# Attention loop: the first group of weighted values of each pair of slots issued behind the round's last scores

### What is the reference?

```python
def _L0_attn_b_ref(x, attn_qkvw, attn_qkvb, attn_ow, attn_ob):
    HEADS = 32
    B, S, H = x.shape                      # (2, 512, 512)
    hd = H // HEADS                        # 16
    qkv = (x @ attn_qkvw + attn_qkvb).reshape(B, S, 3, HEADS, hd)
    q, k, v = (jnp.transpose(qkv[:, :, i], (0, 2, 1, 3)) for i in range(3))
    scores = jnp.einsum('bhqd,bhkd->bhqk', q, k) * (1.0 / np.sqrt(hd))
    probs = jax.nn.softmax(scores, axis=-1)
    ctx = jnp.einsum('bhqk,bhkd->bhqd', probs, v)
    ctx = jnp.transpose(ctx, (0, 2, 1, 3)).reshape(B, S, H)
    return ctx @ attn_ow + attn_ob
...
x = x + _L0_attn_a_ref(_layernorm(x), ...)   # gate, top-k pruning, up, down
x = x + _L0_ffn_ref(_layernorm(x), ...)      # dequantized feed-forward
x = x + _L0_attn_b_ref(_layernorm(x), ...)
x = x + _L0_ffn_ref(_layernorm(x), ...)
```

### What was edited?

`weigh(k)` of a group with k % 4 == 0 (the first of each pair of slots) is issued behind `scores(t + 1, 1)` and `scores_t(e + 1)` of the same round instead of ahead of them. The other three groups of a pair keep their place. No instruction is added or removed, and the waits inside the functions are the same.

```diff
@@ -1700,11 +1700,14 @@
                         pe.wait_ge(max_done, 2 * STEPS)
                         pe.wait_ge(cx_lo, HB)
                     project_out(0, (t - 128) // 4, range(HB)).then_inc(o_full, 1)
-                if e >= CH:
-                    weigh((e - 4) // 2)
+                k = (e - 4) // 2
+                if e >= CH and k % 4 != 0:
+                    weigh(k)
                 if t < STEPS:
                     scores(t + 1, 1)
                 scores_t(e + 1)
+                if e >= CH and k % 4 == 0:
+                    weigh(k)
                 if e < CH:
                     qkv_unit(1, 8 + e + 1)
             for k in range(2):
```

### What did one profiled run look like?

The page is one execution under the profiler, slowest core; times in us unless marked ns, Lnnn a source line. Parts: engine busy times, 40 slices in busy tenths (PEclk is TensorE's granted clock), DMA queues, the critical chain, the costliest instruction groups (busy, mean ns, idle before and its releaser), DMA issues.

```text
span 874.0 us, 11724 instructions
## 1 busy us (share of the span) xinstructions
PE 795.0 (91%) x4033; PEld 327.6 (37%) x4033; DVE 701.0 (80%) x1212; ACT 425.0 (49%) x580; POOL 431.3 (49%) x640
## 2 busy tenths in 40 slices
PE   3999999988989969989998988888899799999997
PEld 1555454533334524434433211111123344334443
DVE  5887746769998668798846799999997888977886
ACT  4796556465333234433302477777763444333442
POOL 0488868986661008746674947943912022111121
PEclk9999999999999989999999999999999999999999
DMA  9745553342210050000170103213522000000001
GB/s 365 239 126 160 161 144 101 108 119 64 62 25 1 1 216 1 1 0 1 37 109 2 36 14 59 62 30 43 56 26 25 1 1 0 1 25 25 0 1 49
DMA packets 49337, 54.54 MB, mean 62 GB/s; under 512 B 11660, under 2 KB 40316, under 8 KB 49276
## 3 DMA queue, kind: packets, MB, share of 16 engines
q1 hardware_dynamic: 41980, 47.86, 20.1%
q0 software_dynamic: 7296, 5.91, 4.2%
HBM read 41.02 MB, written 2.10 MB: 49 GB/s over the span
## 4 chain that ended last, share of the span: by engine, by line
PE 53%; DVE 28%; issue 8%; ACT 6%; POOL 3%; DMA 0%; DVEq 0%; ACTq 0%
PE ps L1509 14%; PE ps L1373 11%; DVE work L1275 10%; PE ps L1374 10%; PE ps L1375 10%; PE ps L1662 3%; ACT work L649 3%; DVE wa L1120 2%; DVE wa L1131 2%; PE ps L1635 2%; DVE wa L874 1%; PE ps L1382 1%; POOL wa L551 1%; PE ps L1456 1%; POOL work L530 1%
## 5 line engine op out<-in xcount | busy, mean ns | idle before, releaser
L1509 PE MATMUL ps<-work,wf 128*128 128x512 f16 x896 | 237.7, 387 | 16.6 <-DVE wa L1131 6.6
L530 POOL TENSOR_TENSOR work<-work 128x512 f16<-128x512 f32 x56 | 64.8, 1157 | 267.1 <-ACT work L739 267.1
L1275 DVE TENSOR_REDUCE work<-ps 128x1 f16<-128x512 f32 x256 | 159.8, 683 | 7.1 <-PE ps L1635 7.0
L781 ACT ACTIVATE wa<-ps 128x1024 f32<-128x1024 f32 x128 | 126.0, 1023 | 57.3 <-PE ps L1648 57.3
L1120 DVE SCALAR_TENSOR_TENSOR wa<-ps,work,wa 128x512 f32<-128x512 f32 x168 | 125.2, 745 | 23.8 <-PE ps L1509 19.5
L1131 DVE SCALAR_TENSOR_TENSOR wa<-ps,work,wa 128x512 f32<-128x512 f32 x168 | 125.4, 746 | 22.6 <-PE ps L1509 17.3
L1509 PEld LDWEIGHTS ps<-work,wf 128*128 128x128 f16 x896 | 85.6, 99 | 136.1 <-DVE wa L1131 16.1
L730 ACT ACTIVATE wa<-ps,work 128x512 f32<-128x512 f32 x112 | 76.1, 679 | 105.5 <-PE ps L1509 105.5
L1373 PE MATMUL ps<-wa,work 128*128 128x512 f16 (+1 forms) x328 | 121.5, 370 | 4.8 <-DVE wa L874 3.6
L1374 PE MATMUL ps<-wa,work 128*128 128x512 f16 (+1 forms) x328 | 121.5, 370 | 0.0
L1375 PE MATMUL ps<-wa,work 128*128 128x512 f16 (+1 forms) x328 | 121.3, 370 | 0.0
(11 more groups left out here) (146 smaller groups left out, 1175.1 us busy)
## 6 DMA issues: line engine op xcount, KB each, us to landing
work<-in_gate_z SPq DMA_DIRECT2D x28, 128.0 KB, 2.9
work<-in_gate_w SPq DMA_DIRECT2D x28, 128.0 KB, 3.0
work<-in_up_z SPq DMA_DIRECT2D x28, 128.0 KB, 2.8
work<-in_up_w SPq DMA_DIRECT2D x28, 128.0 KB, 2.9
work<-in_down_z SPq DMA_DIRECT2D x28, 128.0 KB, 3.0
work<-in_down_w SPq DMA_DIRECT2D x28, 128.0 KB, 2.2
work<-in_down_s SPq DMA_DIRECT2D x28, 128.0 KB, 2.9
work<-in_qkvw SPq DMA_DIRECT2D x1, 3072.0 KB, 10.5
```

The costliest lines, as they stand in the source:

```text
L530: pool.tensor_tensor(h_t[b][1], h_f[b], h_t[b][0], ALU.subtract).then_inc(hf_lo, 1)
L781: act.activation(probs[kb % PB][:, t % 2, :, :], ps[:, 3 + t % 2 * 2:5 + t % 2 * 2, :], ACT.Exp, scale=HD ** -0.5).then_inc(exp_done, 1)
L1275: dve.tensor_reduce(maxima[:, p % 2, at:at + 1], ps[:, r % 3, :], AX, ALU.max).then_inc(max_done, 1)
L1509: mm = pe.matmul(ps[:, bank, :], w[:, g, ib * P:(ib + 1) * P], x_in[part][:, g, :], start=part == 0, stop=part == 1)
```

### How fast was the old version?

| what | value |
|---|---|
| time, median of three runs | 877.84 us (876.42 to 879.66) |
| the profiled execution's own time | 875.93 us |
| its span | 874.0 us |
| granted clock, mean | 0.988 |
| PE busy | 795.0 us (91%) |
| DVE busy | 701.0 us (80%) |
| ACT busy | 425.0 us (49%) |
| POOL busy | 431.3 us (49%) |
| L1275, the maxima on DVE | 256 instructions, 159.8 us busy |
| L1662, the groups of `weigh` on PE | 512 matmuls of float32, four for a group |

### What was predicted before the run?

The prediction took DVE's maxima to set the pace of the attention loop, with one stop per pair. 877.84 - 7.0 (the stops) - 0.7 (rounds where no scores are left) = 870.1 us, between 868.4 and 873.0 us.

### Faster or slower?

The edit hardly moved the run time (-0.4%).

The changed kernel took 874.29 us (median of seven runs, 872.57 to 874.89) beside 877.59 us (median of seven, 876.07 to 879.66) for the kernel before: ratio 0.996, 95% interval 0.9945 to 0.9975. In a second comparison the unedited changed kernel took 872.34 us beside 877.32 us, ratio 0.9926 (0.9894 to 0.9957). It is faster, by 3.3 us (0.4%) in the first comparison and 5.0 us in the second, where 7.7 us were forecast.

The account below looks back on a forecast made before the run.

Parts of the forecast that it names:

- whole stop of 0.58 us: Attention loop, once per pair: DVE's stop between maxima should go entirely, 12 x 0.58 = 7.0 us.
- the chain: Attention loop: DVE's next scores stand behind the group for which PE waits 0.73 us on ACT's copy; 7.0 us in all.
- margin of 0.06 us: Behind the moved group: next round's scores ready at 549.24, some 0.06 us before DVE wants them.
- way to the other side: Attention loop: margin fails, DVE still stops 0.58 us and 0.39 us more per pair, 882.5 us; slower by over 0.5%: 0.02.
- the rounds without scores: Where no scores are left, ACT's exponentials wait on PE; two rounds with a moved group give 0.7 us for both.

### Why was the prediction right on the direction and wrong on the size?

**The result in short.** The change was forecast to take 7.7 us off (870.1 us, at most 873.0); it took 3.3 us off (874.29 beside 877.59). In the traces the attention loop, from its first to its last copy of weighted sums by ScalarE, went from 163.01 to 159.75 us. Two steps of the prediction failed. It let VectorE's whole stop of 0.58 us per pair of slots go, but 0.22 us of it stayed. And it put the clock of TensorE at nothing: in both traces of the changed kernel the granted clock fell to half for 6.8 us where VectorE's four reciprocals stand, and that pair took 3.1 us more. The fall is the larger of the two and the main cause of the shortfall in the traced executions; without it the loop took about 156.7 us (156.65 with the reciprocals four steps later, 156.81 with them spread). Without it the forecast would have missed by 1.3 us only. How much of the shortfall of the median times is the fall is not shown (see what stays open).

**Right: the chain.** The prediction said that VectorE's maxima set the pace, that they stop once a pair because the next scores wait behind the group that waits for ScalarE's copy, and that moving the group frees them. The moved order removed TensorE's wait for the copy entirely (8.8 us in 12 waits before, no such wait after), and each ordinary pair fell from 10.76 to 10.30 us. The first eight pairs gave 3.73 us and the three behind the reciprocals 1.40; the two pairs between them lost 2.66 us (see the clock, below), and the last two gave 0.79, which makes the 3.26 us between 163.01 and 159.75.

**Wrong in size: the whole stop of 0.58 us.** The prediction let the moved group start as soon as the copy ended, at 547.85 us of the old trace, which left VectorE a margin of 0.06 us. But in TensorE's order the group also stands behind the two matmuls of transposed scores. The last scores start at 545.28 us in the new trace, the group 0.54 us later at 545.82, and the next round's scores at 546.82; the forecast, moved by the 2.26 us between the two traces, would have been 545.59 for the group and 546.59 for the scores. Both are 0.23 us late, the margin is used up, and VectorE stops for 0.22 us. The prediction had named the failing margin as its way to the other side, with 0.39 us more per pair than before; the margin did fail, but the stop became shorter, not longer. A pair gave 0.46 us instead of 0.58, so twelve pairs would give 5.5 us, not 7.0. 0.36 of the 0.46 is the shorter stop; the other 0.10 is that the same 16 maxima kept VectorE busy for 2.44 + 7.46 = 9.90 us instead of 1.85 + 8.16 = 10.01. With the group one score further on the stop behind it was gone, which shows that the scores held up behind the group caused it; but the pair took 10.42 us, since that group then crowds the next one, and a stop of 0.24 us came one round later. The Trainium skill, "PSUM — Partial Sum Buffer", section "Engine vs sequencer instructions", says that matmuls start and complete in program order; here the traces agree, the group (545.82) starts behind the transposed scores (545.29) though the copy had ended at 545.44.

**Right: the rounds without scores.** 0.7 us was forecast for the end of the loop; the last two pairs went from 20.75 us (667.06 - 646.31) to 19.96 (663.41 - 643.45), 0.79 us.

**Missed: the granted clock.** The prediction had no term for it, and the trace that it was read from showed full clock throughout the loop. Among the reciprocals TensorE was busy 2.50 of 4.7 us in the changed kernel. Its clock was at half for 6.8 us, its groups of weighted values took 1.93 us instead of 1.06, VectorE stopped for 1.74 and 1.30 us, and the pair took 15.42 us instead of 12.29. The same came in the second trace of the changed kernel (15.46 us) and in the one of the kernel before with only this group moved (15.27 us).

The move alone does not make the clock fall: two further traces of the kernel before had a fall there as well, at a cost of 1.55 and 0.24 us, and so had the changed kernel with this group put back, at a cost of 1.72. The move makes the fall dear. At its old place the group runs ahead of the fall or while VectorE has reciprocals and filled banks to work on; in the trace of the kernel with the other moved groups one score further on it ran there at half clock (1.91 us), and VectorE did not stop behind it. At the new place it runs inside the fall, ahead of the scores for which VectorE waits. Falls of the same 6.8 us cost 3.0 to 3.2 us with the group moved and 1.6 and 1.7 with it at its old place.

What brings the fall is shown less firmly. With the four reciprocals in a row at their first place seven of eight traces had a fall behind them. With them spread over twelve steps, TensorE's order being that of the changed kernel, one trace had none, and with the row four steps later one trace had none either. The lightest 5 us of TensorE among the reciprocals were 3.3 us busy in the kernel before, both where the fall came and where it did not, and 3.8 us busy in the two traces without a fall in which the reciprocals had been moved. So the lighter load among the reciprocals is the likely cause; chance is not excluded.

The Trainium skill, "TensorE: Matmul & The Clock Gate", Part 1, says of this clock that "the default state is throttled, and activity releases the throttle"; the traces agree, each fall in the loop came behind a stretch in which TensorE was lightly loaded, and none in the dense pairs of 10.30 us, where it is busy for 9.67 us. The Trainium skill, "TensorE: Matmul & The Clock Gate", section "Terms", puts the penalty at about the throttled time times the share of the clock that is lost. That would be an estimate of 3.4 us for 6.8 us at half clock: with the group moved the stops were 3.04 us, and with it at its old place 1.72 us. The measured stops decide; the rule comes near only where VectorE waits for what TensorE does at half clock.

**The sum.** All of the 7.7 us were forecast for the loop. The stop of 0.22 us that stays takes 1.5 from that, the end of the loop adds 0.1, and the loop without a fall gives 6.36 us (163.01 - 156.65). The fall takes 3.1 more, which leaves 3.26 us (163.01 - 159.75). Beside the other two traces of the kernel before (164.53 and 163.20 us) the gain in the loop is 4.8 and 3.4 us. That 3.26 us agree with the 3.3 us between the medians is partly luck: outside the loop single executions differ by more.

**What stays open.** The whole times do not show the 3.1 us. Compared on one chip, the kernel with the reciprocals four steps later took 871.78 us and the unedited changed kernel 872.34, with executions from 866.83 to 874.88 us. Only two of its executions were traced, one of them the slowest of its seven, so how often the fall comes in it is not known, and neither is its share in the median. Nor is it known why the fall lasted 3.4 us in two traces and 6.8 us in five.

Moving this one group alone cost 2.9 us of loop time between two traces, yet the medians were equal (878.10 beside 877.32 us, ratio 1.0003, 0.9989 to 1.0017). Part of it is that the kernel before has falls in the loop itself, 0.6 us in the mean of its three traces. The rest, up to 2.3 us, was not found; its runs had a granted clock of 0.985 in the mean, those of the kernel before 0.983, which points to fewer falls elsewhere, but only one of them was traced. In that trace the part behind the loop took 207.0 us, where two of three traces of the kernel before had 208.5 and 208.7. How often the fall comes in the kernel before is known from three traces alone.

### What carries over to other kernels?

When work is moved behind other work on an in-order engine, count everything that then stands ahead of it and everything that it then stands ahead of; a margin of 0.06 us was gone with two matmuls that stood in front. Look for the places of the loop where another engine has extra work: there TensorE has less to do, its clock may fall, and whatever stands ahead of the next result on TensorE is paid at half speed. Spreading such a row of extra work is worth trying; here the one trace of it had no fall and a loop 3 us shorter, though the whole time did not show it. Before a forecast of under one per cent, a single trace is not enough to say that a stretch runs at full clock; here it was the one in three that did.

### What did the hardware show that was not expected?

- A stretch in which TensorE was half busy (2.50 of 4.7 us) and never idle for more than 1.24 us was followed by a granted clock of 0.50, 6.8 us in all, in the changed kernel; its second trace had the same fall.
- The fall at this place differs from one execution to the next: in the kernel before it was absent, 3.4 us long (one stop of 0.24 us) or 6.8 us long (1.55 us of stops).
- A fall of the same length costs 1.6 to 1.7 or 3.0 to 3.2 us by nothing but the place of one group of weighted values (four matmuls in the program, eight records in the trace) in TensorE's order.
